# GpSimd's operations on weights and inner activations as two half-width instructions each

## What was changed

Six GpSimd tensor_tensor instructions are each issued as two on neighbouring halves of their columns: four per weight chunk (2 x 256 columns for 512), and the two on the inner activations (2 x 512 columns for 1024; where GpSimd has only 512 columns it remains one instruction). Semaphore counts follow. The waits of the other engines still ask for both halves; only GpSimd's own waits between the steps of weight rounding go by halves.

```diff
--- before.py
+++ after.py
@@ -229,6 +229,10 @@
         LATE = 2
         ALL_STEPS = B + FFN_LAG + 3
 
+        def pieces(b, one):
+
+            return sum(1 if i in one else 2 for i in range(b + 1))
+
         def batch(k, lag, late=LATE):
 
             if k - lag - late == B - 1:
@@ -493,24 +497,37 @@
                     low_part(p, i, 2 * p + i + 1)
 
 
+            W2 = 512 // 2
+
             def weight_scaled(c):
                 gp.wait_ge(wam_done, c + 1)
                 if c >= 2:
 
-                    gp.wait_ge(wq_done, c - 1)
-                gp.tensor_tensor(blocks(w_y[:, c % 2, :]), blocks(wf[:, c, :]), per_block(w_am[:, c, 1, :]),
-                                 ALU.mult).then_inc(wy_done, 1)
+                    gp.wait_ge(wq_done, 2 * (c - 1))
+                for h in range(2):
+                    at = slice(W2 * h, W2 * (h + 1))
+                    gp.tensor_tensor(blocks(w_y[:, c % 2, at]), blocks(wf[:, c, at]),
+                                     per_block(w_am[:, c, 1, W2 // MXB * h:W2 // MXB * (h + 1)]),
+                                     ALU.mult).then_inc(wy_done, 1)
 
             def weight_rounded(c):
 
                 gp.wait_ge(wm_done, c + 1)
-                gp.tensor_tensor(w_y[:, c % 2, :], w_y[:, c % 2, :], w_m[:, c % 2, :], ALU.add).then_inc(pool_w, 1)
-                gp.wait_ge(pool_w, 2 * c + 1)
-                gp.tensor_tensor(w_y[:, c % 2, :], w_y[:, c % 2, :], w_m[:, c % 2, :],
-                                 ALU.subtract).then_inc(pool_w, 1)
-                gp.wait_ge(pool_w, 2 * c + 2)
-                gp.tensor_tensor(blocks(w_q(c)), blocks(w_y[:, c % 2, :]), per_block(w_am[:, c, 2, :]),
-                                 ALU.mult).then_inc(wq_done, 1)
+                for h in range(2):
+                    at = slice(W2 * h, W2 * (h + 1))
+                    gp.tensor_tensor(w_y[:, c % 2, at], w_y[:, c % 2, at], w_m[:, c % 2, at], ALU.add
+                                     ).then_inc(pool_w, 1)
+                for h in range(2):
+                    at = slice(W2 * h, W2 * (h + 1))
+                    gp.wait_ge(pool_w, 4 * c + h + 1)
+                    gp.tensor_tensor(w_y[:, c % 2, at], w_y[:, c % 2, at], w_m[:, c % 2, at], ALU.subtract
+                                     ).then_inc(pool_w, 1)
+                for h in range(2):
+                    at = slice(W2 * h, W2 * (h + 1))
+                    gp.wait_ge(pool_w, 4 * c + h + 3)
+                    gp.tensor_tensor(blocks(w_q(c)[:, at]), blocks(w_y[:, c % 2, at]),
+                                     per_block(w_am[:, c, 2, W2 // MXB * h:W2 // MXB * (h + 1)]),
+                                     ALU.mult).then_inc(wq_done, 1)
 
             def residual(b):
 
@@ -557,8 +574,10 @@
                 if b >= 2:
 
                     gp.wait_ge(iq8_done, b - 1)
-                gp.tensor_tensor(blocks(y_s[:, b % 2, 0:n]), blocks(inter[:, b % 2, 0:n]),
-                                 per_block(i_am[:, b, 1, 0:n // MXB]), ALU.mult).then_inc(ys_done, 1)
+                for a in range(0, n, F // 2):
+                    z = a + F // 2
+                    gp.tensor_tensor(blocks(y_s[:, b % 2, a:z]), blocks(inter[:, b % 2, a:z]),
+                                     per_block(i_am[:, b, 1, a // MXB:z // MXB]), ALU.mult).then_inc(ys_done, 1)
 
             def inner_back(b):
 
@@ -567,8 +586,10 @@
                 if b >= 2:
 
                     gp.wait_ge(itr_done, b - 1)
-                gp.tensor_tensor(blocks(i_q[:, b % 2, 0:n]), blocks(i_q8[:, b % 2, 0:n]),
-                                 per_block(i_am[:, b, 2, 0:n // MXB]), ALU.mult).then_inc(iq_done, 1)
+                for a in range(0, n, F // 2):
+                    z = a + F // 2
+                    gp.tensor_tensor(blocks(i_q[:, b % 2, a:z]), blocks(i_q8[:, b % 2, a:z]),
+                                     per_block(i_am[:, b, 2, a // MXB:z // MXB]), ALU.mult).then_inc(iq_done, 1)
 
             def shift_lowest(b):
 
@@ -1003,13 +1024,13 @@
 
                 y, m = w_y[:, c % 2, :], w_m[:, c % 2, :]
                 if n == 1:
-                    ve.wait_ge(wy_done, c + 1)
+                    ve.wait_ge(wy_done, 2 * (c + 1))
                     mark("wb", ve.tensor_scalar(y, y, W_MAX, -W_MAX, ALU.min, ALU.max))
                 elif n == 2:
                     own("wb")
                     if c >= 2:
 
-                        ve.wait_ge(wq_done, c - 1)
+                        ve.wait_ge(wq_done, 2 * (c - 1))
                     mark("wb", ve.tensor_scalar(m.bitcast(I32), y.bitcast(I32), EXPONENT_BITS, None,
                                                 ALU.bitwise_and))
                 elif n == 3:
@@ -1026,10 +1047,10 @@
 
             def inner_clamped(b):
                 own("inner")
-                ve.wait_ge(ys_done, b + 1)
+                ve.wait_ge(ys_done, pieces(b, SHARED))
                 if b >= 2:
 
-                    ve.wait_ge(iq_done, b - 1)
+                    ve.wait_ge(iq_done, pieces(b - 2, (B - 1,)))
                 ve.tensor_scalar(i_q8[:, b % 2, :], y_s[:, b % 2, :], ACT_MAX, -ACT_MAX, ALU.min, ALU.max,
                                  saturate=False).then_inc(iq8_done, 1)
                 if b == B - 1:
@@ -1276,7 +1297,7 @@
 
             def weight_transpose(c):
                 for c in (c, c + 1):
-                    pe.wait_ge(wq_done, c + 1)
+                    pe.wait_ge(wq_done, 2 * (c + 1))
                     for i in range(4):
                         last = pe.transpose(w_src(c)[:, 128 * i:128 * i + 128], w_q(c)[:, 128 * i:128 * i + 128],
                                             ident_b[:, :])
@@ -1308,7 +1329,7 @@
                 last.then_inc(gu_done, 1)
 
             def inner_transpose(b):
-                pe.wait_ge(iq_done, b + 1)
+                pe.wait_ge(iq_done, pieces(b, (B - 1,)))
                 if b == B - 1:
                     pe.wait_ge(last_back, 1)
                 if b == 0:
```

## The program it belongs to

```python
def layer(x, ctx, mask, Wq, bq, Wk, bk, Wv, bv, w_gate, w_up, w_down):
    x = x + xattn(layernorm(x), ctx, mask, mask, Wq, bq, Wk, bk, Wv, bv)
    xn = layernorm(x)
    gate = einsum('bsh,oh->bso', q_act(xn), q_w(w_gate))
    up = einsum('bsh,oh->bso', q_act(xn), q_w(w_up))
    inter = silu(gate) * up                      # [8, 128, 1024]
    return x + einsum('bsh,oh->bso', q_act(inter), q_w(w_down))

def quantize_mx(v, ...):                         # q_act and q_w, blocks of 32 on the last axis
    amax = max(abs(block))
    scale = exp2(floor(log2(amax)) - 2)
    return quantize_elem(block / scale) * scale
```

## The kernel as it stood

| what | us |
|---|---|
| median of 3 runs | 233.27 |
| lowest, highest | 230.4, 235.94 |
| the profiled execution's own time | 232.58 |
| its span in the trace | 230.7 |
| VectorE (DVE) busy | 193.3 (84%) |
| TensorE (PE) busy | 155.2 (67%) |
| GpSimd (POOL) busy | 147.5 (64%) |
| ScalarE (ACT) busy | 128.4 (56%) |
| mean granted TensorE clock, share of full | 0.867 |

### Its profile

One profiled execution on the slowest core, in us unless ns is written; L12 is line 12 of the kernel. 1 busy time (PEld: TensorE's weight loads), 2 busy tenths in 40 slices (PEclk: granted clock), 3 DMA queues, 4 the chain that ended last, 5 costly groups with the idle time before them and its releaser, 6 DMA issues.

```text
span 230.7 us, 4090 instructions
## 1 busy us (share of the span) xinstructions
PE 155.2 (67%) x1365; PEld 60.9 (26%) x1368; DVE 193.3 (84%) x346; ACT 128.4 (56%) x250; POOL 147.5 (64%) x183
## 2 busy tenths in 40 slices
PE   1734389872886787776768777683885657657384
PEld 0111144431222232221222322121121214334253
DVE  7576399898699998999899799979656999899950
ACT  3433110653586678785688797783785226445242
POOL 4146016866177579778867447899943678977870
PEclk9985555996599979999799999998599559999889
DMA  5679999931736811111101121011212100000002
GB/s 162 172 202 286 292 217 201 284 104 40 204 82 182 258 32 36 31 42 31 28 27 32 29 50 31 26 33 29 52 28 55 41 6 5 21 23 23 23 26 68
DMA packets 21876, 20.27 MB, mean 88 GB/s; under 512 B 4744, under 2 KB 20512, under 8 KB 21856
## 3 DMA queue, kind: packets, MB, share of 16 engines
q1 hardware_dynamic: 20224, 18.49, 31.3%
q0 software_dynamic: 624, 0.93, 1.4%
q10 hardware_dynamic: 1008, 0.60, 1.3%
HBM read 10.96 MB, written 2.56 MB: 59 GB/s over the span
## 4 chain that ended last, share of the span: by engine, by line
DVE 25%; PE 25%; issue 16%; POOL 11%; ACT 9%; DMA 7%; ACTq 1%; POOLq 1%; SPq 1%
DVE negmax L910 10%; PE o_bank L1258 7%; ACT probs L774 6%; PE s_bank L1231 5%; POOL qk_p L570 4%; PE r_bank L1208 4%; DMA sg<-sg 3%; PE o_bank L1179 2%; DVE xn L1024 2%; DMA fill_d<-wf 2%; DMA den_c<-att_d 2%; DVE probs L1033 2%; DVE w_am L949 1%; PE o_bank L1281 1%; DVE w_am L942 1%
## 5 line engine op out<-in xcount | busy, mean ns | idle before, releaser
L910 DVE TENSOR_REDUCE negmax<-r_bank 128x4 f32<-128x1024 f32 x64 | 77.3, 1212 | 8.3 <-PE r_bank L1208 8.3
L774 ACT ACTIVATE probs<-s_bank 128x512 f32<-128x512 f32 x112 | 60.6, 593 | 25.7 <-PE s_bank L1231 25.6
L1258 PE MATMUL o_bank<-probs,v_s 128*9 128x256 f32 x512 | 43.6, 415 | 8.0 <-ACT probs L774 6.2
L1231 PE MATMUL s_bank<-qs,ks 64*128 64x256 bf16 x224 | 23.7, 293 | 17.0 <-ACT probs L774 13.9
L1208 PE MATMUL r_bank<-ks,qs 64*128 64x256 bf16 x256 | 27.9, 301 | 5.6 <-DVE negmax L910 4.3
L1306 PE MATMUL r_bank<-qk_f,x_qt 128*128 128x512 bf16 x61 | 18.3, 437 | 13.4 <-DVE xn L1024 12.5
L501 POOL TENSOR_TENSOR qk_r<-wf,w_am 128x512 f32<-128x512 f32 x12 | 13.4, 1118 | 11.9 <-DVE w_am L957 11.9
L728 ACT ACTIVATE sg<-r_bank 128x512 f32<-128x512 f32 x16 | 9.6, 597 | 15.8 <-PE r_bank L1306 15.8
L507 POOL TENSOR_TENSOR qk_r<-qk_r 128x512 f32<-128x512 f32 x12 | 15.3, 1273 | 4.1 <-DVE qk_r L1017 4.1
L560 POOL TENSOR_TENSOR cs<-xn,probs 128x512 f32<-128x512 f32 (+1 forms) x8 | 13.3, 1668 | 6.6 <-DVE probs L957 6.6
L509 POOL TENSOR_TENSOR qk_r<-qk_r 128x512 f32<-128x512 f32 x12 | 15.4, 1286 | 0.9
(11 more groups left out here) (122 smaller groups left out, 324.3 us busy)
## 6 DMA issues: line engine op xcount, KB each, us to landing
ks<-qk_p SPq DMA_DIRECT2D x23, 128.0 KB, 2.8
qs<-qk_p SPq DMA_DIRECT2D x23, 128.0 KB, 2.5
att_d<-o_sb SPq DMA_DIRECT2D x32, 36.0 KB
xs<-in_x SPq DMA_DIRECT2D x4, 256.0 KB, 4.7
cs<-in_ctx SPq DMA_DIRECT2D x4, 256.0 KB, 4.5
wf<-in_L_ffn_w_gate SPq DMA_DIRECT2D x1, 1024.0 KB, 15.2
wf<-in_L_ffn_w_up SPq DMA_DIRECT2D x1, 1024.0 KB, 17.3
wf<-in_L_ffn_w_down SPq DMA_DIRECT2D x1, 1024.0 KB, 5.9
```

What stands on the lines that cost most here:

```text
L774: act.activation(probs[:, u % PR, :, :], s_room(b, n, e).rearrange("p (i t) -> p i t", t=T), ACT.Exp, scale=1.0 / SQRT_HD).then_inc(exp_do ...
L910: ve.tensor_reduce(negmax[:, b % 2, th, :, 2 * g:2 * g + 2], r_bank[m % 2][:, :, :].rearrange("p e (i s) -> p e i s", s=S), op=ALU.max, ax ...
L1231: last = pe.matmul(s_room(b, n, e)[:, T * i2:T * (i2 + 1)], ks[rows, 2 * h4 + i2, cols_of(b, 128, 128 * sh)], qs[rows, 2 * h4 + i2, cols_o ...
L1258: last = pe.matmul(o_bank[g // 2][32 * j:32 * j + HD + 1, T * (g % 2):T * (g % 2 + 1)], v_s[:, TH * b + sh, H2 * e + 2 * g + i2, :], probs ...
```

## On the chip

New time over old: 1.0081, so slower.

The changed kernel takes 235.75 us (median of 20 runs, 232.61 to 238.91) against 233.57 us for the kernel before (20 runs, 230.40 to 236.21). The ratio is 1.0081, with a 95% interval of 1.0049 to 1.0112: slower by about 1.9 us.

The account below looks back on a forecast made before the run. Bound by TensorE, ScalarE and VectorE's row maxima in the softmax loop, then by GpSimd's two inner-activation operations from 196 to 222 us. Sum: 233.3 - 1.5 - 0.7 + 1.6 = 232.7 us, range 229.3 to 236.0.

Parts of the forecast that it names:

- 0.7 us won in the early inner batches: Inner stage, early batches, where statistics follow one blocked clamp: halving the GpSimd operations wins about 0.7 us.
- A half-width instruction lets a blocked VectorE operation in about 0.5 us earlier: Softmax loop, twelve weight chunks: engines take turns at instruction boundaries, so VectorE waits less; minus 1.5 us on the path.
- the estimated 3 us: Softmax loop: VectorE waiting falls by 3 us over twelve chunks, about half of it on the path.
- 0.7 us a chunk, mostly off the path: GpSimd's weight work: two halves cost 0.17 us more an instruction, 0.7 a chunk, mostly off the path.
- But the small operations behind it then wait for the second half, so nothing is won: Inner stage, one batch: the clamp comes in between the halves, but small VectorE operations then wait, so no gain.
- 0.38 a batch, over four full batches plus 1.6 us: Inner stage, full batches: 1024 columns as two of 512 cost 0.19 us more each; plus 1.6 us in all.
- The strongest way to slower: Softmax loop: GpSimd's growth reaches the path through shift rows and row scaling; with the inner 1.6, 243 us; slower 0.13.

## Afterwards

### Why the prediction was wrong

It said 232.7 us, a small gain within a range of 229.3 to 236.0, from three terms: 1.5 us won with the weights, 0.7 us won in the early inner batches, 1.6 us lost in the full ones (its own working, four times 0.38, gives 1.5). Measured were 235.75 us against 233.57 before, a ratio of 1.0081 (1.0049 to 1.0112): the time lies inside the range, the direction was wrong.

**Main cause.** The loss is VectorE kept out by a run of GpSimd instructions without a gap, for the most part at one place on the path, in the stretch that holds 1.46 of the 1.80 us that the traces leave to the change. With whole operations GpSimd pauses between the steps of a chunk's rounding, because each step waits for the end of the one before; the add ended at 157.29 us and the subtract began at 157.36, and VectorE's clamp of the last weight chunk, which had been blocked since 155.47, came in there. With halves, the first half of a step depends on the first half of the step before, which is long done, so the pause goes and the clamp lasts through five GpSimd instructions: 3.62 us against 2.10. The weight copy behind it, and TensorE's transpose behind the copy, come later (5.07 us from clamp to transpose against 4.21). With the inner operations whole and the weights halved the ratio was 1.0125 (1.0046 to 1.0205); putting the pause back in that one chunk of twelve, with all of the weights' halves kept, gave 1.0014 (0.9968 to 1.0060), and putting it back everywhere but there 1.0098 (1.0058 to 1.0138). That the longer waits take the loss away is shown. That a pause works by letting VectorE in is borne out by a count over eight traces (blocked VectorE operations were passed over at none of 57 gaps of 0.08 to 0.20 us in GpSimd's row, and at 76 of 213 ends of its instructions without a gap), but it is not the whole rule: with longer waits in every chunk this clamp, at 1.67 us, got in where there was no gap.

A smaller part is a second place of the same kind, ahead of the last row maximum: a mask on 16 columns took 1.48 us instead of 0.59, GpSimd ran on past it, and the row maximum behind it came about 0.8 us later. Up to there halving had won 0.4 us.

**The step that failed: "A half-width instruction lets a blocked VectorE operation in about 0.5 us earlier", worth 1.5 us.** It took the two engines to change turns at each instruction's end. They exclude each other, as it said, but an end is only a chance to change. VectorE's waiting did not fall by the estimated 3 us: up to the first inner product its busy time, in which such waiting counts, rose from 147.9 to 148.8 us. The weight clamps grew by 2.6 us in sum (7.2 to 9.8), and all the rest together gained 1.7. The estimate rested on single instances. In place of the 1.5 us won, the traces have 1.8 us lost up to that product. With the weights in the same halves but longer waits between the steps, and the inner operations whole, the kernel took 232.39 us, a ratio of 0.9952 (0.9912 to 0.9992): a gain of the kind that the step hoped for, about 1.1 us, is there once GpSimd pauses. The row that would have warned was in the same trace: the clamp at 155.47 us, 2.10 us long, which had already failed to get in between the shift rows and the add. The Trainium skill, page "SBUF — State Buffer", section "SBUF: two separate sides", says that of a GpSimd operation and a VectorE one in a two-port mode or with two inputs in SBUF, whichever starts first gets the shared ports for the whole instruction and the other blocks. The rows agree for this clamp, which in the kernel before ended 0.28 us after GpSimd's add and takes 0.41 us when free; they do not show its mode. Who comes next when both want the ports, the page does not say.

**"0.7 us a chunk, mostly off the path": right in both.** GpSimd's weight work grew by 0.71 us a chunk, 8.5 us in all. That this was not the cost is shown by the kernel with the weights in the same halves and longer waits, at 0.9952 (0.9912 to 0.9992). In quarters, where GpSimd's busy time is 21.4 us above that before and the ratio 1.0558, its longer work may count too; that was not taken apart.

**"But the small operations behind it then wait for the second half, so nothing is won": right.** The inner clamps fell by 4.5 us in sum and the two small operations behind them rose by 2.5 and 1.1. Halving only the inner operations gave 1.0001 (0.9942 to 1.0060).

**"0.38 a batch, over four full batches plus 1.6 us": mis-sized.** The period of a full batch grew from 4.80 to 4.93 us, 0.13. Two halves of 512 columns took 2.05 to 2.06 us where the estimate had 2.10, and the remainder of the clamp, which used to follow the scaling back, now lies inside it, so that only the masks' 0.42 us follow where 1.02 us did. The early batches won 0.8 us where 0.7 was said: the products of the third batch start 3.05 us later than before, those of the sixth 2.25 (203.52 and 205.77). Together the inner stage came out near zero, not at plus 0.9: from first product to last result copy it took 55.7 and 56.0 us in the two kernels with halved inner operations, and 55.9 to 56.0 in three of the six with whole ones. The other three had 54.3 to 54.4, and the interval of 1.0001 is wide enough to hold 0.9 us, so the timing alone does not refute this term.

**The strongest way to slower** put GpSimd's longer work on the path, 243 us. The direction was right and the mechanism wrong for halves: it is not how long GpSimd works, but that it does not pause.

### What to carry to other kernels

Where GpSimd and VectorE keep each other out, count the places at which GpSimd stands still, not its instructions: splitting a dependent chain of operations in halves, each waiting for its own half alone, removed the very pauses in which VectorE always got in here. If such a chain must be split for another reason, let each step wait for all pieces of the step before, and look first at VectorE operations of this kind with a handover to TensorE behind them. And where runs of one kernel spread by 2.5%, compare stages of the traces before believing a difference of spans: of 4.75 us between these two traces, 2.95 lay in stretches that differ as much between executions of the same instructions or come before the change acts.

### What the runs showed of the hardware

- A blocked VectorE tensor_scalar can be passed over at the end of a GpSimd instruction and again at the next: five instructions (3.6 us) with halves, thirteen (5.6 us) with quarters. Where GpSimd's row has a gap, even one of 0.08 us, VectorE was not passed over in any of 57 instances in eight traces; where it has none, in 76 of 213.
- It can also get in without a gap: between the two halves of the scaling back in the inner stage (clamps of 1.3 us there), between two adds (the clamp of 1.67 us), and at the end of the longest clamps themselves (3.62 and 5.61 us). The boundary inside that pair of adds was taken in one trace and passed by in another, with the same instructions up to there. What decides was not found; no run here was aimed at it.
- Two adds of 256 columns took GpSimd 1.39 to 1.40 us together where one of 512 took 1.26: 0.14 for the split.
- The stretch from the first inner product to the last result copy took 54.3 to 54.4 us in three and 55.9 to 56.0 us in three of six profiled executions with the same instructions there. In the last but one of the 40 slices of the page TensorE's granted clock was 8 or 9 tenths in the three short ones, and 5 or 6 tenths in the three long ones; that the clock is the cause was not tested.
